# The second token stage's bias: from TensorE's ones products to a GpSimd add

### What is the reference?

```python
x = x + attn_a(layernorm(x))   # causal attention, 16 heads of 16
x = x + ffn(layernorm(x))
x = x + attn_b(layernorm(x))   # grouped keys and values, rotary positions
x = x + ffn(layernorm(x))
# ffn(h) = h @ quantised(kernel) + bias + (h @ a) @ b
```

### What does the change do?

In the second token stage GpSimd adds the bias to x1 in a tile of its own, behind that round's `turn_pairs`, as the third stage does. The second residual takes this sum. The ones products, the bias parts and their making in the weights phase go.

```diff
-                nc.gpsimd.memset(const["ones"][:, :], 1.0).then_inc(built, 1)
-                nc.gpsimd.memset(w["bias_parts"][:, :], 0.0).then_inc(built, 1)
-                pool.wait_ge(built, 9)
+                pool.wait_ge(built, 7)
...
-                pool.wait_ge(loaded, 16 * (3 + SUB))
-                rest = w["bias"][:, 0:2, :].rearrange("p s e -> p (s e)")
-                for k in range(3):
...
-        else:
-            x1_bias = two("x1_bias", [P, SUB, E])
-            x1_bias_ready = sem("x1_bias_ready")
+        x1_bias = two("x1_bias", [P, SUB, E])
+        x1_bias_ready = sem("x1_bias_ready")
...
                 def ffn_product(t, r, k):
                     wait(pe, x2_ready, t)
-                    if project:
-                        for m in range(2):
-                            nc.tensor.matmul(y_ffn[:, 2 * m:2 * m + 2, :].rearrange("p s e -> p (s e)"),
-                                             const["ones"][:, :], w["bias_parts"][:, :], start=True, stop=True,
-                                             skip_group_check=True)
                     pe.wait_ge(flip_f_copied, t + 1)
-                    rows_times(y_ffn, flip_f[k % 2], w["ffn"], y_ffn_ready, begun=bool(project))
+                    rows_times(y_ffn, flip_f[k % 2], w["ffn"], y_ffn_ready)
...
                     if project and rotate:
                         turn_pairs(*rotate)
-                    if not project and attend:
+                    if attend:
                         add_bias(*attend)
...
                     if project:
                         wait(dve, norm_ready["f"], t - 1)
-                        base = x1[k]
-                    else:
-                        dve.wait_ge(x1_bias_ready, t + 1)
-                        base = x1_bias[k % 2]
-                    nc.vector.tensor_tensor(x2[k % 2][:, :, :], y_ffn[:, :, :], base[:, :, :], ALU.add)\
+                    dve.wait_ge(x1_bias_ready, t + 1)
+                    nc.vector.tensor_tensor(x2[k % 2][:, :, :], y_ffn[:, :, :], x1_bias[k % 2][:, :, :], ALU.add)\
                         .then_inc(x2_ready, 1)
```

More of the change, by code:

```diff
@@ L93, in weights_phase @@
         pairs_b = sb("pairs_b", [P, (E + KB) // 2])
-        bias_part, bias_rest = sb("bias_part", [P, 2 * E], BF16), sb("bias_rest", [P, 2 * E])
         norm_a = sb("norm_a", [P, 2 * E])
@@ L115, in weights_phase @@
         squared, summed = sem("squared"), sem("summed")
-        rooted, bias_step, scaled, high = sem("rooted"), sem("bias_step"), sem("scaled"), sem("qkv_high")
+        rooted, scaled, high = sem("rooted"), sem("scaled"), sem("qkv_high")
         with nc.Block() as block:
@@ L695, in turn, with rows_times @@
                     mm.then_inc(ready, 1)
-                def rows_times(dst, lhs, rhs, ready, begun=False):
+                def rows_times(dst, lhs, rhs, ready):
                     for s in range(SUB):
@@ L700, in rows_times @@
                             mm = nc.tensor.matmul(dst[:, s, :], lhs[:, c, s * P:(s + 1) * P], rhs[:, c, :],
-                                                  start=(c == 0 and not begun), stop=(c == EC - 1),
-                                                  skip_group_check=begun)
+                                                  start=(c == 0), stop=(c == EC - 1))
                     mm.then_inc(ready, 1)
@@ L1485, in build @@
              "kv_b": sb("w_kv_b", [P, EC, P]), "out_b": sb("w_out_b", [P, EC, E]),
-             "bias_parts": sb("w_bias_parts", [P, 2 * E], BF16),
              "ffn": sb("w_ffn", [P, EC, E]), "bias": sb("w_bias", [P, SUB, E])}
         const = {"spare": ctx.enter_context(nc.semaphore("spare")), "eps": sb("eps", [P, 1]),
-                 "ident": sb("ident", [P, P]), "ones": sb("ones_bf16", [P, P], BF16),
+                 "ident": sb("ident", [P, P]),
                  "hide": sb("hide", [P, BANK], BF16), "unscale": sb("unscale", [P, 2, H]),
```

### What did one profiled run look like?

One profiled execution on the slowest core, in us unless ns is written; L12 is line 12 of the kernel. 1 busy time (PEld: TensorE's weight loads), 2 busy tenths in 40 slices (PEclk: granted clock), 3 DMA queues, 4 the chain that ended last, 5 costly groups with the idle time before them and its releaser, 6 DMA issues. The chain is left out here.

```text
span 5205.9 us, 126005 instructions
## 1 busy us (share of the span) xinstructions
PE 4809.5 (92%) x46136; PEld 1759.8 (34%) x46168; DVE 4698.3 (90%) x9136; ACT 4199.0 (81%) x8044; POOL 1376.1 (26%) x2943
## 2 busy tenths in 40 slices
PE   7979888988988887999699999999999999999799
PEld 4632222222222225776122222222222222222288
DVE  7879999999999976998899999999999999999455
ACT  3538888888888885666499999999999999999843
POOL 0004554555455443556000101010101000000122
PEclk8979999999999998999699999999999999999999
DMA  5743443334434425554111111111111111111176
GB/s 178 243 150 72 87 90 93 85 87 92 91 85 88 92 68 166 161 161 128 33 42 52 47 50 48 50 48 50 47 50 48 49 48 50 48 49 46 53 201 177
DMA packets 380883, 455.99 MB, mean 88 GB/s; under 512 B 129960, under 2 KB 274888, under 8 KB 380264
## 3 DMA queue, kind: packets, MB, share of 16 engines
q1 hardware_dynamic: 380264, 447.93, 32.2%
HBM read 265.19 MB, written 178.26 MB: 85 GB/s over the span
## 5 line engine op out<-in xcount | busy, mean ns | idle before, releaser
L1454 DVE TENSOR_REDUCE b_bank_max<-b_scores 128x2 f32<-128x1024 f32 x2048 | 2338.4, 1216 | 26.5 <-PE b_scores L1287 25.3
L1393 ACT ACTIVATE b_probs<-b_scores_t 128x512 f32<-128x512 f32 x4096 | 2226.7, 597 | 157.5 <-PE b_scores_t L1300 72.8
L1393 ACT ACTIVATE a_probs<-a_scores_t 128x512 f32<-128x512 f32 (+1 forms) x2560 | 1284.0, 555 | 289.0 <-PE a_scores_t L1300 262.8
L1318 PE MATMUL b_out_acc<-b_probs,b_v_ones 128*32 128x256 f32 x16384 | 1309.1, 391 | 45.8 <-issue 24.1
L1448 DVE CUSTOM_DVE_ANT_0 a_added<-a_scores,hide 128x128 bf16<-128x128 f32 (+3 forms) x2048 | 909.1, 486 | 93.5 <-PE a_scores L1287 74.8
L1318 PE MATMUL a_out_acc<-a_probs,a_v_ones 128*32 128x256 f32 (+1 forms) x10240 | 765.3, 371 | 2.4 <-ACT a_out_tile L1376 2.4
L1224 POOL TENSOR_SCALAR_AFFINE_SELECT a_probs<-a_probs 128x128 f32<-128x128 f32 x2048 | 556.3, 292 | 431.6 <-ACT a_probs L1393 422.0
L1318 PEld LDWEIGHTS b_out_acc<-b_probs,b_v_ones 128*32 128x32 f32 x16384 | 324.6, 108 | 911.5 <-issue 496.7
L1454 DVE TENSOR_REDUCE a_bank_max<-a_scores 128x2 f32<-128x1024 f32 x512 | 620.5, 1212 | 6.9 <-PE a_scores L1287 2.3
L1300 PE MATMUL b_scores_t<-b_q_ops,b_k_ops 50*128 50x512 f16 x3072 | 599.6, 387 | 8.5 <-ACT b_probs L1393 5.8
L1287 PE MATMUL b_scores<-b_k_ops,b_q_ops 48*128 48x512 f16 x3072 | 590.9, 381 | 10.1 <-DVE b_bank_max L1454 10.1
(11 more groups left out here) (176 smaller groups left out, 4698.4 us busy)
## 6 DMA issues: line engine op xcount, KB each, us to landing
attended_a<-a_out_tile SPq DMA_DIRECT2D x64, 512.0 KB, 9.1
attended_b<-b_out_tile SPq DMA_DIRECT2D x64, 512.0 KB, 2.8
a_recip_wide<-recip_a SPq DMA_DIRECT2D x63, 512.0 KB
b_recip_wide<-recip_b SPq DMA_DIRECT2D x63, 512.0 KB
t_x_tile<-in_x SPq DMA_DIRECT2D x48, 512.0 KB, 4.0
a_q_ops<-q_parts_a SPq DMA_DIRECT2D x288, 64.0 KB, 5.0
a_k_ops<-k_parts_a SPq DMA_DIRECT2D x288, 64.0 KB, 5.2
b_q_ops<-q_parts_b SPq DMA_DIRECT2D x288, 64.0 KB, 2.3
```

The costliest lines, as they stand in the source:

```text
L1318: mm = nc.tensor.matmul(out_acc[32 * j:32 * j + 32, to:to + queries], v_ones[g][:, i, j % KH, :], probs[(g * NB + n) % NB_BUF][:, j, at:at ...
L1393: nc.scalar.activation(probs[(g * NB + n) % NB_BUF][:, j, 0:WIDTH[n]], scores_t[(G * NB * g + x) % ST][:, 0:WIDTH[n]], ACT.Exp, scale=unsc ...
L1454: ins = nc.vector.tensor_reduce(dst, bank[:, :, 0:hi - lo], AX.X, ALU.max)
```

### How fast was the old version?

| what | value |
|---|---|
| time, median of 3 runs (lowest to highest) | 5206.51 us (5201.68 to 5206.59) |
| the profiled execution's own time | 5207.61 us |
| its span in the trace | 5205.9 us |
| TensorE, VectorE busy, of the span | 92%, 90% |
| ScalarE, GpSimd busy, of the span | 81%, 26% |
| t2: FFN products, first and last bias product | start 1995.0 and 2449.3 us |
| t3: VectorE's second residual, first and last | start 4964.1 and 5201.2 us |

### What did the forecast say?

TensorE was taken to set the second stage at 14.77 us a tile; a VectorE-GpSimd loop adds some 2.2 us, 66 us over 30 tiles, less a little for tiles where VectorE slips in: 5262 us, range 5192 to 5282.

### Did it help?

New time over old: 1.0124, so slower.

| what | value |
|---|---|
| time before, in the runs beside it | 5206.55 us median (5201.68 to 5206.76, 4 runs) |
| time after | 5269.28 us median (5267.69 to 5272.49, 4 runs) |
| after / before | 1.0124, interval 1.0106 to 1.0141: slower by 1.2%, clear of noise |
| span of the profiled execution after | 5267.4 us |

A forecast was written before the change was run, and what follows sets the result against it.

The forecast's parts named there:

- What bounds the stage: Second token stage: TensorE sets it, busy 99.63 of 100 us; VectorE idles 0.9 us a tile, GpSimd some 6.
- The predicted loop: Second token stage: late VectorE operations delay the swaps starting GpSimd's next round; some 2.2 us a tile, about 17 us.
- while GpSimd runs: Second token stage: VectorE's operations on two SBUF tiles wait during GpSimd's operations, the new 2.35 us add included.
- the wait: Behind GpSimd's addition: VectorE's next two-SBUF-tile operation, offset or second subtraction, waits up to 2.35 us for the add.
- the tiles taken off: Second token stage: a little off the 66 us over 30 tiles, for tiles where VectorE slips in first.
- what TensorE gives back: Second token stage: two ones products removed, about 0.44 us a tile; 14 us over 32 tiles if nothing else moved.
- The way to the other side: Second token stage: offset and second subtraction get in ahead of the add; 0.44 us a tile falls, to about 5194 us.

### Why was the prediction right?

The time, 5269.28 us against a forecast of 5262, and the mechanism both held. That the size came so close is in part luck, as told below.

**What bounds the stage.** The step said: TensorE sets the second stage before, VectorE has 0.9 us of idle time a tile, GpSimd some 6. All three held. With the products taken away and no add in their place, the stage shrank by 9.3 us; with the add done beside the kept products, the kernel took 5267.14 us, so VectorE could not bear the add at that place; and with the add started 0.7 us later the kernel took 5199.61 us, so GpSimd could.

**The main cause of the 63 us.** While GpSimd reads SBUF for its bias add, VectorE's operations on two SBUF tiles stand still. The changed kernel starts the add right behind GpSimd's last sum, just where VectorE has three such operations in a row: first subtraction, offset, second subtraction. The 128x4 offset took 3.35 us instead of 0.16 or 1.02, and everything behind it in VectorE's and ScalarE's lists, and then TensorE, came 2.0 to 2.2 us later in each tile (16.80 us, then 17.02, after 14.78). The predicted loop is in the rows: 11.56 us of GpSimd from VectorE's first swap to the end of the add, 0.02 to the end of the offset, 5.19 of VectorE to the next first swap. The kernel before with only the add put in took 5267.14 us; with a fill of 2.22 us in the add's place, which reads nothing, it took 5205.36 us, the time of before. So the prediction's "while GpSimd runs" was too wide: the fill kept GpSimd running and held nobody up. The Trainium skill says this in "SBUF — State Buffer", section "Who interferes with whom": a VectorE instruction with two SBUF inputs contends with a GpSimd instruction that reads SBUF, not with one that only writes. These runs agree, with 3.39 us for the offset beside the add and 0.16 beside the fill.

**Where the size was off: the wait.** The prediction's step was that VectorE's next such operation "waits for up to 2.35 us", one add, at about 2.2 us a tile over 30 tiles. The offset in fact waited through two GpSimd operations, the rest of the last sum and the whole add, 3.35 us; in return the first subtraction no longer lost 1.1 us in every second tile, and VectorE's wait for TensorE shrank by 0.35. The net 2.0 to 2.2 us a tile came out as forecast, but as a sum of other parts. The runs show the simpler sum: with the products taken away and no add, the loop through VectorE and GpSimd takes 14.45 us, and with the add's 2.35 us it takes 16.80. The prediction did not see that this loop stood so close below TensorE's 14.77 us, and why it put 2.2 us and not 2.35 on top of that it did not say; here lies the luck.

**Where the size was off: the tiles taken off.** From 66 us for 30 tiles the prediction took some 10 off, for tiles in which VectorE slips in before the add. There were none: once the stage was filled, from the fourth tile on, either the offset (3.3 to 3.4 us) or the first subtraction (2.5 to 4.1 us) stood in every tile of the trace. The stage grew by 62.2 us, and the forecast was 7 us low.

**Where the size was off: what TensorE gives back.** The prediction took 0.44 us a tile, 14 us in all, from the products. With the products taken away alone a tile fell by 0.33 us and the stage by 9.3 us; the kernel's median moved by 5.3 us, with an interval from 0.9982 to 1.0001 that just reaches no change. The missing 0.11 us is the loop through VectorE and GpSimd again: without products and add it takes 14.45 us (9.25 of GpSimd, 0.01 to the end of the offset, 5.19 of VectorE), since the offset already waits for GpSimd's last sum, and TensorE's relief beyond that is not felt.

**The way to the other side** was that both VectorE operations get in ahead of the add. In the changed kernel they did not. Made to do so by one semaphore wait ahead of the add, the add lay beside the second residual and the statistics, as that step described, and the kernel took 5199.61 us rather than the 5194 forecast for it, for the reason just given.

### What carries over to other kernels?

A GpSimd operation is not free because GpSimd idles: look at what VectorE runs beside it. Work that reads SBUF belongs beside VectorE operations with one SBUF operand (a PSUM operand, statistics, a shuffle: in the changed kernel one of 128x512 took 0.74 us at 2119.00, beside GpSimd's product from 2118.58 to 2120.20, and 0.73 us at 2117.77, with GpSimd idle), and one semaphore wait that moves it by 0.7 us was worth 70 us here (5269.28 to 5199.61). A tiny VectorE operation with a long duration (128x4 in 3.35 us) is a wait that the busy share hides; compare its end with the end of GpSimd's operation. And an engine's idle time need not be spare: GpSimd idled 5.3 to 6.0 us a tile before the change, but it was waiting for VectorE, in a loop of the two that stood only 0.33 us below the stage's limit.

### What did the hardware show that was not expected?

The offset lost its turn. In one tile of the changed kernel the first subtraction, waiting since 2109.10, got in between two GpSimd operations: the one ended at 2109.37, and the next took 1.59 us rather than 1.26. The offset, waiting from 2110.04, did not: GpSimd's sum ended at 2111.04, but the add, whose row starts at 2111.00, went through undelayed (2.37 us, against 2.35 in t3) with VectorE still waiting. With the fill in the add's place the offset did get in behind the same sum: the sum ended at 2216.94, the offset at 2216.97. The page of the Trainium skill named above, "SBUF — State Buffer", says in its section "SBUF: two separate sides" that of a VectorE operation with two SBUF inputs and a GpSimd operation that reads SBUF, whichever starts first gets the port pair that the two engines share, for the whole instruction; that is not how these rows read, where the one that had stood longer came second. Which of two waiting operations is let in was not tried further and stays open.
